# Attention gated by a feed-forward layer: scores and row maxima as products over 64 rows, both heads together, with three shared pairs of banks

## The edit

Keys and queries are kept as four tiles, high and low part of both heads (head 0 in rows 0 to 63, head 1 in rows 64 to 127). Every score tile is the sum of four products over 64 rows (high x high, low x high, high x low, and ones x minus the row maximum), issued for one head and then the other; the maxima pieces too are one product over 64 rows for each head. The DMA copies of keys and queries and the fills of their spare rows are gone. One exponential takes both heads. Splits are one instruction for both heads. Three pairs of PSUM banks serve everything but PV and the sums, in the order of TensorE's list; a step waits for what used its pair before. Exponentials have 12 slots. W_O's first six products collect in a bank of their own and are added in (LP) ahead of the end. The lists are new, and the idle products F stand near the start.

```diff
-LEAD = 8
 ORDER = {
     "pe": [
-        "D.0 D.1 X.0 D.2 D.3 D.4 D.5 D.6 X.1 D.7 K.0.0 Q.0 K.0.1 Q.1 B.0.0 B.0.1 V.0.1 W1.3 W1.0 B.0.2 B.0.3 V.0.0",
-        "K.1.0 B.0.4 B.0.5 V.0.3 V.0.2 K.1.1 B.1.0 W1.1 B.1.1 S.0.0 K.2.0 B.1.2 S.0.1 W1.2 B.1.3 S.0.2 S.0.3 Q.2",
-        "S.0.4 K.2.1 S.0.5 B.1.4 S.0.6 PV.0.0 S.0.7 B.1.5 S.0.8 W2 B.2.0 S.0.9 PV.0.1 PV.0.2 B.2.1 S.0.10 S.0.11",
...
+        "D.0 D.1 X.0 D.2 D.3 D.4 K.0.0 F.0 X.1 D.5 D.6 F.1 Q.0 K.0.1 F.2 W1.1 B.0.0 D.7 B.0.1 B.0.2 F.3 V.0.1 V.0.3",
+        "B.0.3 B.0.4 Q.1 W1.0 B.0.5 K.1.0 K.1.1 Q.2 F.4 F.5 B.1.0 B.1.1 F.6 F.7 S.0.0 S.0.1 B.1.2 S.0.2 B.1.3 S.0.3",
...
-    RING = 8
+    RING = 12
...
+    entry, free_pairs, in_pair, before = {}, [0, 1, 2], {}, {}
+    for at, e in enumerate(order_pe):
+        if e in entry or (e[0] not in ("X", "K", "Q", "V", "W1", "W2", "S", "B", "O") and e != ("PV", PAIRS - 1, 0)):
+            continue
+        members = [e]
+        if e in use and order_pe[at + 1] in use:
+            members = [e, order_pe[at + 1]]
+        if e[0] in ("O", "PV"):
+            members = [("O", p) for p in range(PAIRS - 1)] + [("PV", PAIRS - 1, 0)]
+        pair = free_pairs.pop(0)
+        for half, member in enumerate(members):
+            entry[member] = (pair, half)
+        before[e] = in_pair.get(pair, [])
+        in_pair[pair] = members
+        if e[0] in ("O", "PV"):
+            end_pair = pair
+        else:
+            free_pairs.append(pair)
+    halves_before = {}
+    for e in work:
+        halves_before[e] = sum(entry[other] == entry[e] for other in work[:use[e]])
...
-        keys = [sb(f"keys{i}", [P, 2, SEQ], F32R) for i in range(3)]
-        keys_b = [sb(f"keys_b{i}", [P, 2, SEQ], F32R) for i in range(3)]
-        qs = [sb(f"qs{i}", [P, 2, OWN], F32R) for i in range(3)]
-        qs_b = [sb(f"qs_b{i}", [P, 2, OWN], F32R) for i in range(3)]
+        k_hi = [sb(f"k_hi{i}", [P, SEQ], F32R) for i in range(3)]
+        k_lo = [sb(f"k_lo{i}", [P, SEQ], F32R) for i in range(3)]
+        q_hi = [sb(f"q_hi{i}", [P, OWN], F32R) for i in range(3)]
+        q_lo = [sb(f"q_lo{i}", [P, OWN], F32R) for i in range(3)]
+        less_max = [sb(f"less_max{i}", [P, OWN], F32R) for i in range(3)]
+        ones_r = sb("ones_r", [P, P], F32R)
...
-        score = ctx.enter_context(nc.psum_tensor("score", [P, 2, BANK], F32))
-        maxes = ctx.enter_context(nc.psum_tensor("maxes", [P, 2, BANK], F32))
-        proj = [psum(f"proj{i}") for i in (0, 1)]
+        pairs = [ctx.enter_context(nc.psum_tensor(f"pair{i}", [P, 2, BANK], F32)) for i in range(3)]
...
-                if e[0] in ("K", "Q") and e[1] == 0:
-                    sp.wait_ge(*freed(e))
-                    hi, lo = (t.bitcast(F32) for t in wide_of(e))
-                    for h in (0, 1):
-                        if e[0] == "K":
-                            blk, wide = e[2], k_wide[e[2]]
-                            tok = slice(blk * BANK, (blk + 1) * BANK)
-                            placed = [(keys[0][lo_half(h), h, tok], hi), (keys[0][up_half(h), h, tok], lo),
-                                      (keys_b[0][lo_half(h), h, tok], hi)]
-                        else:
-                            wide = q_wide
-                            placed = [(qs[0][lo_half(h), h, :], hi), (qs[0][up_half(h), h, :], hi),
-                                      (qs_b[0][lo_half(h), h, :], lo)]
-                        for dst, part in placed:
-                            sp.dma_start(shaped(dst.bitcast(F32), part), part[lo_half(h)]).then_inc(wide, 16)
-                elif e[0] == "K":
-
-                    p = e[1]
-                    for blk in (0, 1):
-                        sp.wait_ge(hi_done, split_no["K", p, blk] + 1)
-                    for h in (0, 1):
-                        sp.dma_start(keys_b[p % 3][lo_half(h), h, :].bitcast(F32),
-                                     keys[p % 3][lo_half(h), h, :].bitcast(F32)).then_inc(k_twice[p % 3], 16)
-                elif e[0] == "Q":
-
-                    p = e[1]
-                    sp.wait_ge(hi_done, split_no[e] + 1)
-                    for h in (0, 1):
-                        sp.dma_start(qs[p % 3][up_half(h), h, :].bitcast(F32),
-                                     qs[p % 3][lo_half(h), h, :].bitcast(F32)).then_inc(q_twice[p % 3], 16)
...
+            def claim(e):
+
+                for earlier in before.get(e, []):
+                    pe.wait_ge(*freed(earlier))
...
-                    if i == 0 and p:
-                        pe.wait_ge(*freed(("K", p, 0)))
-                        pe.wait_ge(q_twice[p % 3], twice(p))
-                    elif i == 0:
+                    if i == 0:
                         pe.wait_ge(hi_done, split_no["Q", p] + 1)
                         pe.wait_ge(hi_done, split_no["K", p, 0] + 1)
-                    if i == FIRST_LATE and p:
-                        pe.wait_ge(*freed(("K", p, 1)))
-                    elif i == FIRST_LATE:
+                    if i == FIRST_LATE:
                         pe.wait_ge(hi_done, split_no["K", p, 1] + 1)
-                    n = piece_no[e]
-
-                    if p == 0 and i >= 2:
-                        pe.wait_ge(max_free, n - 1)
-                    if p:
-                        pe.wait_ge(max_free, n)
-                    banks = banks_of_piece(p, i)
+                    claim(e)
                     for h in (0, 1):
-                        if p:
-                            last = mm(banks[:, h, 0:width], qs[p % 3][:, h, t * P:(t + 1) * P],
-                                      keys[p % 3][:, h, key:key + width], start=True, stop=True)
-                        else:
-                            wide_q, wide_k = wide_of(("Q", 0))[0], wide_of(("K", 0, key // BANK))[0]
-                            last = mm(banks[:, h, 0:width], wide_q[lo_half(h), t // 2, (t % 2) * P:(t % 2 + 1) * P],
-                                      wide_k[lo_half(h), key % BANK:key % BANK + width], start=True, stop=True)
+                        last = mm(pair_of(e)[:, h, 0:width], q_hi[p % 3][lo_half(h), t * P:(t + 1) * P],
+                                  k_hi[p % 3][lo_half(h), key:key + width], start=True, stop=True)
                     last.then_inc(max_full, 1)
                 if e[0] == "S":
-                    _, p, c = e
-                    s, h = c // 2, c % 2
-                    n = p * 2 * NS + c
-                    if c == 0:
-                        if p < 3:
-                            pe.wait_ge(aux_ready, 4 * (p + 1))
+                    _, p, s = e
+                    if s == 0:
                         pe.wait_ge(*freed(("Q", p)))
                         pe.wait_ge(*freed(("K", p, 0)))
-                        if p:
-                            pe.wait_ge(q_twice[p % 3], twice(p))
-                            pe.wait_ge(k_twice[p % 3], twice(p))
-                        else:
-                            pe.wait_ge(q_wide, 96)
-                            pe.wait_ge(k_wide[0], 96)
-                    if s == 0:
-                        pe.wait_ge(m_ready, 2 * p + h + 1)
-                    if SLOTS[s][0][0][0] * P == BANK and h == 0:
+                    if SLOTS[s][0][0][0] * P == BANK:
                         pe.wait_ge(*freed(("K", p, 1)))
-                        if p == 0:
-                            pe.wait_ge(k_wide[1], 96)
-                    if n >= 2:
-                        pe.wait_ge(exp_done, n - 1)
+                    claim(e)
+                    kh, kl, qh, ql, lm = (t[p % 3] for t in (k_hi, k_lo, q_hi, q_lo, less_max))
                     for j, col in SLOTS[s][0]:
-                        dst = score[:, n % 2, col:col + queries_of(j)]
                         tile, seen = slice(j * P, (j + 1) * P), slice(STEP * j, OWN)
-                        mm(dst, keys[p % 3][:, h, tile], qs[p % 3][:, h, seen], start=True, stop=False)
-                        last = mm(dst, keys_b[p % 3][:, h, tile], qs_b[p % 3][:, h, seen], start=False, stop=True)
+                        for k, q in ((kh, qh), (kl, qh), (kh, ql), (ones_r, lm)):
+                            for h in (0, 1):
+                                if q is lm and j == 0:
+                                    pe.wait_ge(m_ready, 2 * p + h + 1)
+                                last = mm(pair_of(e)[:, h, col:col + queries_of(j)],
+                                          k[lo_half(h), :] if q is lm else k[lo_half(h), tile],
+                                          q[lo_half(h), seen], start=(k is kh and q is qh), stop=(q is lm))
...
-                    for i in (0, 1):
-                        mm(proj[i][:, 0:HALF], wo_sb[:, p, :], z[:, p, i * HALF:(i + 1) * HALF],
-                           start=(p == 0), stop=False)
+                    if p < LAST - 1:
+                        last = mm(end[:, 0, :], wo_sb[:, p, :], z[:, p, :], start=(p == 0), stop=(p == LAST - 2))
+                    else:
+                        pe.wait_ge(exp_done, PAIRS * NS)
```

(159 more changed lines are left out.)

2 lines of the change are left out of this document (removed), and 61 rows, old and new, of the table ORDER.

## What the kernel has to compute

```python
xn = layernorm(x)                        # x: 4 x 1024 x 128
k, q, v = W_K @ xn, W_Q @ xn, W_V @ xn   # 16 heads of 64
scores = q . k, causal mask (-1e10), / sqrt(64)
attn = softmax(scores)
s = W_O @ (attn @ v)
g = silu(relu(xn @ W1 + b1) @ W2 + b2)   # 128 -> 512 -> 128
out = x + s * g
```

## Where the time went without the edit

| | before |
|---|---|
| time, median of 3 | 169.93 us (169.7 to 170.21) |
| profiled execution | 168.87 us, span 167.1 us on its slowest core |
| PE busy | 158.5 us (95%), 980 instructions |
| DVE busy | 129.1 us (77%), 305 instructions |
| ACT busy | 115.3 us (69%), 260 instructions |
| POOL busy | 96.5 us (58%), 95 instructions |
| chain that ended last | PE 78%, DVE 4%, POOL 3%, DMA 3% |

### Its profile

The page is one execution under the profiler, slowest core; times in us unless marked ns, Lnnn a source line. Parts: engine busy times, 40 slices in busy tenths (PEclk is TensorE's granted clock), DMA queues, the critical chain, the costliest instruction groups (busy, mean ns, idle before and its releaser), DMA issues.

```text
span 167.1 us, 3031 instructions; the slowest of 8 cores (163.4 to 167.1 us)
## 1 busy us (share of the span) xinstructions
PE 158.5 (95%) x980; PEld 116.5 (70%) x980; DVE 129.1 (77%) x305; ACT 115.3 (69%) x260; POOL 96.5 (58%) x95
## 2 busy tenths in 40 slices
PE   6997975999999999999999999999999999999796
PEld 5764552765597948769777677857757885797775
DVE  2846999479979899988899779997767699956523
ACT  3496849586798898979789768888486766662000
POOL 3399920044393587057625868577888968499000
PEclk9999998799999999999999999999999999999969
DMA  4998485902003400282225104320202430110001
GB/s 129 250 264 291 115 206 132 227 5 63 0 4 71 118 0 0 50 204 69 64 69 127 32 31 108 85 62 3 64 2 67 87 103 7 66 47 21 0 0 63
DMA packets 9436, 13.80 MB, mean 83 GB/s; under 512 B 3148, under 2 KB 4940, under 8 KB 9420
## 3 DMA queue, kind: packets, MB, share of 16 engines
q1 hardware_dynamic: 9132, 13.34, 31.1%
q10 hardware_dynamic: 288, 0.26, 0.5%
HBM read 5.41 MB, written 0.29 MB: 34 GB/s over the span
## 4 chain that ended last, share of the span: by engine, by line
PE 78%; DVE 4%; POOL 3%; DMA 3%; SPq 2%; ACT 2%; issue 1%; POOLq 0%; DVEq 0%
PE z_ps L685 18%; PE score L668 12%; PE score L669 11%; PE maxes L635 11%; PE proj L708 3%; PE proj L523 3%; PE proj L528 3%; PE proj L532 3%; DMA keys_b<-w_hi 3%; PE small L695 2%; DVE acc L985 2%; PE proj L610 2%; POOL acc L493 2%; PE proj L590 2%; PE proj L592 2%; PE proj L591 2%
## 5 line engine op out<-in xcount | busy, mean ns | idle before, releaser
L493 POOL TENSOR_TENSOR acc<-acc,prob 128x768 f32<-128x768 f32 (+5 forms) x44 | 52.5, 1194 | 22.1 <-DVE prob L974 19.9
L826 ACT ACTIVATE prob<-score 128x448 f32<-128x448 f32 (+4 forms) x96 | 44.0, 490 | 18.7 <-PE score L669 17.8
L668 PE MATMUL score<-qs,keys 128*128 128x448 f32 (+7 forms) x128 | 39.6, 326 | 1.3 <-DMA keys_b<-w_hi 1.3
L669 PE MATMUL score<-qs_b,keys_b 128*128 128x448 f32 (+7 forms) x128 | 37.6, 316 | 0.0
L685 PE MATMUL z_ps<-prob,vals 128*64 128x256 f32 (+7 forms) x240 | 32.1, 405 | 0.0
L668 PEld LDWEIGHTS score<-qs,keys 128*128 128x128 f32 x128 | 24.4, 191 | 9.7 <-issue 5.5
L635 PE MATMUL maxes<-keys,qs 128*128 128x512 f32 (+1 forms) x84 | 25.5, 385 | 0.6 <-DVE part_max L958 0.6
L669 PEld LDWEIGHTS score<-qs_b,keys_b 128*128 128x128 f32 x128 | 24.5, 192 | 1.5
L685 PEld LDWEIGHTS z_ps<-prob,vals 128*64 128x64 f32 x240 | 15.4, 136 | 13.3 <-issue 8.7
L958 DVE TENSOR_REDUCE part_max<-maxes 128x2 f32<-128x1024 f32 x15 | 18.4, 1227 | 6.9 <-PE maxes L635 4.8
L974 DVE SCALAR_TENSOR_TENSOR prob<-prob,consts_sb 128x128 f32<-128x128 f32 (+1 forms) x56 | 21.2, 406 | 2.2 <-ACT prob L826 1.9
(11 more groups left out here) (129 smaller groups left out, 247.6 us busy)
## 6 DMA issues: line engine op xcount, KB each, us to landing
keys_b<-keys SPq DMA_DIRECT2D x14, 256.0 KB, 3.7
qs<-qs SPq DMA_DIRECT2D x14, 128.0 KB, 2.3
tokens<-recip_rows SPq DMA_DIRECT2D x14, 128.0 KB, 3.3
early<-wqkv SPq DMA_DIRECT2D x3, 384.0 KB, 8.7
wo_sb<-wo SPq DMA_DIRECT2D x1, 512.0 KB, 9.3
qs<-w_hi SPq DMA_DIRECT2D x4, 128.0 KB, 2.9
keys<-w_hi SPq DMA_DIRECT2D x4, 128.0 KB, 2.6
keys<-w_lo SPq DMA_DIRECT2D x4, 128.0 KB, 2.5
```

Source lines behind the costliest of these rows:

```text
L493: nc.gpsimd.tensor_tensor(a[:, :, q0:OWN], a[:, :, q0:OWN], prob[:, slot % RING, :, col:col + queries_of(j)], ALU.add)\
L668: mm(dst, keys[p % 3][:, h, tile], qs[p % 3][:, h, seen], start=True, stop=False)
L669: last = mm(dst, keys_b[p % 3][:, h, tile], qs_b[p % 3][:, h, seen], start=False, stop=True)
L826: nc.scalar.activation(prob[:, slot % RING, h, 0:width], score[:, n % 2, 0:width], ACT.Exp)\
```

## Measured

Run time went down by 5.5%.

The changed kernel took 160.59 us (median of 4 runs, 160.04 to 164.25), the kernel before 169.81 us on the same chip; the ratio is 0.9452, 95% interval 0.9399 to 0.9506. Ratios leave out executions in which some cores showed a clearly lower clock and a longer time, medians and the highest times do not: 164.25 us here, two of the four (175.63 and 176.08 us) with full-height maxima in the changed kernel, and 185.81 us with the scores full. In the profiled execution all cores are within a microsecond of each other (spans 157.4 to 158.3 us).

What follows compares the result with a forecast made beforehand. TensorE was taken to bound the kernel, with slack on VectorE and ScalarE. Sum: 169.9 - 9 (maxima) - 3 (start) + 3 (narrow score tiles) + 2 (bank waits) = 162.9 us, range 155 to 174.

Steps and rivals of the forecast that it cites:

- The maxima fall to half, 9 us less.: TensorE's maxima on the chain, 18.4 us: one 64-row product per head, run as pairs, should take about half, 9 us less.
- Scores: no gain, 3 us more for narrow tiles.: TensorE's scores, 38.4 us: eight 64-row products in four pairs, same columns; twice the instructions on narrow tiles, 3 us more.
- the strongest way to the other side: Every pair costs near 0.23 us whatever its width: scores 59 us, maxima 11 us, about 180 us in all; slower 0.27.
- the pair of 256 columns at 0.43 us: The other 64-row pair on the old kernel's chain, read as 256 columns in 0.43 us; kept the pair floor open.
- 3 us off at the start, as the copies vanish.: Start of the kernel: DMA copies held the first scores 4.29 us; with TensorE's idle time and reduced clock, 3 us less.
- 2 us of new waits for banks.: Three pairs of banks for everything tie both engines' drains together: 2 us of new waits.
- Splits and exponentials merged: slack, worth nothing.: Splits on VectorE and ScalarE become half as many; that is slack there and worth nothing directly.

## Afterwards

### Why the prediction was right in the total, and where its steps missed

**The outcome.** Forecast were 162.9 us (155 to 174), chance of faster 0.68; measured 160.59 us, 5.5% faster. The main cause is the one that the sum had as its largest term, but with a condition that it lacked: scores and maxima both went to 64 rows per head. With the whole new organisation and every product at full height the kernel took as long as before (ratio 1.0013, 0.9967 to 1.0059), with only the maxima over 64 rows 0.9939, with only the scores over 64 rows 1.0177, with both 0.9452. From the start of the first score to that of the last, within 0.1 us the same on all eight cores, these four need 121.0, 119.7, 125.2 and 114.0 us: against all products full the maxima alone gain 1.3 us, the scores alone lose 4.2, and both together gain 7.0. The second cause is the clock, which the sum had only inside its term for the start. The slowest core before ran at 1.2 GHz from 28.3 to 31.7 and from 158.0 to 161.4 us; against cores at 2.4 GHz in these places it lost 1.2 us between first and last score and 1.6 us behind the last. The changed kernel has no such stretch before 155.8 us.

Put in three parts for the slowest core: up to the first score 3.1 us less, between first and last score 8.1 us less (122.1 to 114.0), behind the start of the last score 2.4 us more (16.4 to 18.8), in all 8.8 us.

**"The maxima fall to half, 9 us less."** Right in kind, too large, and wrong as a term that can be added. From all products full to all over 64 rows, the time that TensorE spends on the maxima fell from 23.0 to 15.1 us, that is by 7.9 us; from the kernel before, by 6.2 us. The step that failed is reading a price from one kind of product (0.23 us for a pair of 512) and moving it to any place. In the old kernel the same edit of the maxima alone made the kernel 3.35% slower, 5.7 us of 169 (ratio 1.0335, 1.0258 to 1.0412): the maxima fell by 2.6 us, the scores between them rose by 4.9. Where neighbours differ in height, the product ahead loses 0.11 us and the one behind 0.12 us, against 0.013 to 0.017 us among equals. The Trainium skill, "TensorEngine Tiling (Array Packing)", Key Properties, says that changing the tiling mode drains TensorE; these starts agree, and give the price here.

The price itself was misread too. The prediction took the two 64-row pairs of the kernel before for one of 512 columns at 0.23 us and one of 256 at 0.43 us. Both have 512 columns, and by their starts they took 0.34 and 0.32 us:

```profile
14.48 0.51 PE L639 MATMUL maxes<-w_hi 64*128 64x512 f32 x2
14.82 0.40 PE L639 MATMUL score<-w_hi 64*128 64x512 f32 x2
15.14 0.39 PE L590 MATMUL proj<-w_hi,xh 128*128 128x256 f32 x1
```

The chain divides them at their ends, which the profile only models. Each of them holds one change of height, 0.11 to 0.12 us on top of 0.21 us of columns. That 0.23 us is nearly what a pair of 512 costs among its own kind in the changed kernel (0.213 + 0.017) is luck.

**"Scores: no gain, 3 us more for narrow tiles."** The first half held, the second was not there. Twice as many products cost 40.2 us, as with the full-height scores in the same organisation (40.2) and 41.8 before. Pairs of 64 columns started 0.08 to 0.11 us apart. For the same reason the strongest way to the other side, a floor of 0.23 us for each pair and 180 us, did not happen; the pair of 256 columns at 0.43 us that was to keep it open did not exist.

**"3 us off at the start, as the copies vanish."** The first scores did start earlier, at 25.5 instead of 28.6 us. But with the 18 copies and their waits put back the kernel took 160.39 us (0.9476, 0.9433 to 0.9519), and the first scores started at 25.6 us. The step that failed: the wait was put down to the copies without asking what would end last in their place. They had kept TensorE waiting for 1.3 us, and put back into the changed kernel they kept it waiting no longer. A part of the 3 us was real in another way, as the stretch at half the clock that cost the slowest core 1.2 us is gone.

From the start of the last score to the end of the span the slowest core took 16.4 us before (cores at the full clock 14.8) and 18.8 us after, and the prediction had no term for that. Most of it is work that the new list moved there. All seven of W_O's steps ahead of its last one now stand behind the last score, six of them with twelve products and 5.4 us of TensorE; before, five of the seven stood ahead of it, and the eight products of the other two took 1.9 us. First the changed kernel, then a core of the kernel before that had the full clock:

```profile
139.71 1.98 PE L633 MATMUL pair<-early,wo_sb 128*128 128x512 f32 x4
146.26 3.68 PE L633 MATMUL pair<-early,wo_sb 128*128 128x512 f32 x8
```

```profile
155.44 1.97 PE L708 MATMUL proj<-early,wo_sb 128*128 128x256 f32 x8
```

Part of it too is the new addition of the sum of the first six steps, 1.4 us in two instructions, which now stand on the chain:

```profile
152.15 0.02 issue
152.17 0.39 ACT z_last L670
...
152.66 0.09 DVE early L922
152.75 0.25 issue
153.00 0.69 DVE sig L929
153.69 0.02 issue
153.71 0.70 DVE xq_sb L931
154.42 0.02 issue
154.44 0.44 DVE sig L938
```

L929 and L931 are that addition. The kernel with the new organisation and all products full shows the same two effects without the shapes: its first score starts at 24.5 to 27.0 us (27.8 to 28.9 before), its last stretch is 18.6 to 18.7 us (14.8 at the full clock before), and so the earlier start and the longer end cancel.

**"2 us of new waits for banks."** Missed: TensorE waited for ScalarE's exponentials 0.2 us in all, and for VectorE in the shared pairs 0.4 us. In the stretches of 20 us from 40 us on TensorE has no idle time until the last scores are through.

**"Splits and exponentials merged: slack, worth nothing."** Right. VectorE's busy time fell from 129.1 to 114.6 us and ScalarE's from 115.3 to 98.6 us; with the same relief (116.2 and 98.5 us) but full-height products the time did not move.

**The sum.** The total came out well since errors cancelled, which is luck: 9 us for the maxima was 3 us too much, the 3 us for narrow tiles and the 2 us for banks were not there, the end grew by 2.4 us where the sum had nothing, and the clock gave back 2.8 us, of which the sum had only the early part, inside its 3 us for the start.

**What stays open.** Of the 8.4 us between the slowest cores with all products full (166.7 us) and with none (158.3 us), 7.0 stand between first and last score on every core, and most of the rest is the early wait of 1.5 us on two of the eight cores of the former; why those two waited is not shown. The number of changes of shape alone doesn't give the times. An estimate of the price of one change of shape is the columns saved over 2.4 per ns (8.5 us, 7.5 in the old kernel, nothing with the scores alone) plus what the time from first to last score rose, over the number of changes added: 0.17 us with the maxima over 64 rows in the old kernel (73 more changes), and against all products full in the new organisation 0.15 with the maxima alone over 64 rows (49 more) and 0.12 with the scores alone (34 more), but 0.06 with both (25 more). Why the last is so low is not shown. The lists were made with the shapes, so another list might give the all-full kernel a better time; that was not tried. Nor was the effect of 12 slots tested apart from the list. How much of the clock's 2.8 us belongs to the change and how much to chance was not tested either. Ahead of its two falls TensorE had been busy for 3.66 of 6.3 us and for 6.54 of 7.4 us; in the changed kernel it was busy for 5.70 of the 6.3 us from 22 us on and for all of 139.5 to 150 us. Two of the eight cores of the kernel before had no fall in their work.

### What to carry to other kernels

Packing two half-height products side by side halves their time only among their own kind; count the changes of shape in TensorE's order before and after, at about 0.1 us on each side, and convert whole phases, not single steps. Price a part from a place where its neighbours are those that it will have. A wait that stands on the chain is worth only what ends next behind it. When the order of the work changes, follow where the work went: a stretch may be shorter because its products stand behind it. And compare cores at the same granted clock before a difference of spans is put down to the change.

### What the runs showed of the hardware

- Taking work away from a full TensorE made the kernel slower: with the maxima over 64 rows among full-height scores 174.85 us instead of 168.94. A change of height between two products costs the one ahead 0.11 us and the one behind 0.12 us, against 0.013 to 0.017 us among equals.
- The lower of the two clocks (granted 0.50) from 28.3 to 31.7 us cost the kernel before 1.2 us, and from 158.0 to 161.4 us 1.6 us, by cores that had it against cores that did not (122.1 against 120.9 us, 16.4 against 14.8 us).
- Partners need not be neighbours. With four products of head 0 and then four of head 1, eight products of 512 columns still took 0.93 us, and the scores of the whole kernel 41.2 us instead of 40.2. The Trainium skill, "TensorE: Matmul & The Clock Gate", Part 3, The mechanism, has products start strictly in program order; here the first product of head 1, fifth in the list, started at 61.52 us, right behind the first of head 0 (61.47) and ahead of the three between them (the next at 61.71). The measurement decides. It was one execution of one such order.
- With all eight cores at this load the mean granted clock of the cores was 0.994 to 1.000 of full in the changed kernel's profiled execution.
